# Seven products in the gate/up stage: P1 kept in SBUF, P2 and P4 on fresh PSUM banks, another order of products and gathers

## The chip, the core and the metric

One core of a Trainium2 chip runs the whole kernel. The metric is the device time of one execution in microseconds; a smaller time is better. The engines are named as in the profile: PE (TensorE), DVE (VectorE), ACT (ScalarE), POOL (GpSimd, which here only issues gathers) and SP (which issues the plain transfers).

## What is computed

64 sequences of 32 rows and 512 features pass through a gated MLP in which each sequence has its own low-rank adapter (rank 16), and then through a small matrix chosen by a condition. Cut to what matters:

```python
def lora_add(base, inp, A, B):
    t = einsum('bri,bni->bnr', A[lora_indices], inp)
    return base + einsum('bor,bnr->bno', B[lora_indices], t) * 0.5
gate = lora_add(einsum('bnh,fh->bnf', x, W_gate), x, A_gate, B_gate)   # F = 1376
up   = lora_add(einsum('bnh,fh->bnf', x, W_up),   x, A_up,   B_up)
act  = silu(gate) * up
x = x + lora_add(einsum('bnf,hf->bnh', act, W_down), act, A_down, B_down)
x = x + einsum('bct,bcd->bdt', x, weights[condition])
```

## The kernel before, in words

The rows are cut into 16 tiles of 128, and two tiles make a pair: pairs 0 to 7. Every fp32 operand is split into a high part (ACT, helper `hi`, L503) and a low part (DVE, helper `lo`, L758; L762 for the adapters' B), and a product is three fp32r matmuls: high by high, high by low, low by high.

A first stage works pair by pair on gate and up. Their 1376 columns are three sections of 352, 512 and 512. A unit is a section s of a tile t, in the order (0,0), (0,1), (1,0), (1,1), (2,0), (2,1), so units 0 to 5. For a unit PE writes a gate bank and an up bank, adds the adapter's part (`lora`, or `lora_half`, 2 matmuls for each of the two banks), ACT takes silu of the gate (L585), DVE multiplies by up (L867) and turns the result into `staging` (L875), and SP spills it to DRAM.

Pairs 0 and 1 are plain. Pairs 2 to 7 treat sections 1 and 2 of both tiles as a 2 by 2 block product and use seven products instead of eight (Strassen-Winograd): P1 to P7, each for gate and for up, 6 matmuls a matrix, 12 in all. Sums of the inputs (`sum_x`, DVE; split by `split_s`) and of the weights (the forms t1 to t4, split in pairs 1 and 2 by `split_forms`) feed them; sums of the results (`add_u3`, L835, and `add_u7`, L841) give units 3 and 5. There are four bank sets (a gate and an up bank each). Before, the order on PE in a fast pair (L1207) is: `base` of unit 0, lora of unit 5 of the previous pair, `base` of unit 1, lora 0, P7 (set 2), lora 1, P1 (set 0), P2 onto set 0 with lora 2, P6 (set 3), P5 (set 3), P4 (set 0) with lora 3, P3 (set 3) with lora 4. ACT copies P1 from set 0 to set 3 (`copy_p1`, L557) before P2 may write, and P7 from set 2 to `e_sb` (`copy_p7`).

All queues are written out by hand and run in order: `fast_pair` of ACT (L606), of DVE (L908) and of PE (L1207), and `pair` of POOL (L462). A step waits on semaphores, so a late step holds up everything behind it on its engine. In each pair DVE ends with `add_u7`, `split_b(2,0)`, `split_a` for the next pair, gating of unit 3, `split_x`, `split_b(2,1)` and `sum_x` for the next pair. It begins the next with gating of unit 4, `split_s`, and then for each tile t the chain that lora 0 and lora 1 need: `mask_t` (L851) and a turn (L856), ACT's `split_t`, DVE's `split_t`, `split_b(0,t)`.

POOL gathers each adapter's A rows (`a_raw`, four gathers a tile, one buffer a tile, free when `split_a` of that tile is done) and B rows (`b_raw`, one gather a unit, one buffer a tile, free when the `split_b` before is done). Before, in pair pr (L462): B of unit (1,0), two of A for pair pr+1, B (1,1), two of A, B (2,0), B (2,1), then B (0,0) of pair pr+1, two gathers of A for pair pr+2, B (0,1), two of A.

The second stage (`down`, L1346) runs 16 tiles through the down projection. Its first tile needs the last adapter product of pair 7, `split_a_dn(0)` and `split_actT(0)` on ACT and DVE; the down weights are split by `split_down` in between.

Of the kernel before, what the change touches and what calls it, by code (L numbers as in the profile page):

```python
# [5 lines left out]
F32 = mybir.dt.float32  # L6
# [5 lines left out]
P = 128  # L12
# [46 lines left out]
def build(nc, x, xT, w_gate, w_up, w_down, a_gu_rows, a_dn_rows, b_rows0, b_rows1, b_rows2, b_dn_rows, mix_rows,  # L59
# [4 lines left out]
    with ExitStack() as ctx:  # L64
# [22 lines left out]
        e_sb = [sb(f"e_sb{m}", [P, 512]) for m in MATRICES]  # L87
        act = [sb(f"act{i}", [P, 512]) for i in range(2)]
# [14 lines left out]
        a_dn_raw = [sb(f"a_dn_raw{e}", [P, TILE_SEQS, A_DN]) for e in range(2)]  # L103
# [40 lines left out]
        ps_down = [[banks[1], banks[4]], [banks[0], banks[3]]]  # L144
# [59 lines left out]
        u7_ready = sem("u7_ready")  # L204
        wide_done = sem("wide_done")
# [217 lines left out]
        def _(pool):  # L423
# [19 lines left out]
            def two_of_a(pr, t, half):  # L443

                q0, q1 = 2 * half, 2 * half + 2
                if pr < PAIRS:
                    gather_a(pr, t, q0, q1)
                else:
                    gather_a_dn(t, q0, q1)

            def first_pair():
# [6 lines left out]
                for t in range(2):  # L458
                    gather_b(1, 0, t)
                    two_of_a(2, 0, t)  # L460

            def pair(pr):  # L462
                for t in range(2):
                    gather_b(pr, 1, t)
                    two_of_a(pr + 1, 1, t)
                for t in range(2):
                    gather_b(pr, 2, t)
                if pr + 1 < PAIRS:
                    for t in range(2):
                        gather_b(pr + 1, 0, t)  # L470
                        two_of_a(pr + 2, 0, t)
# [29 lines left out]
        def _(sc):  # L501
# [77 lines left out]
            def silu(pr, k):  # L579
# [3 lines left out]
                sc.wait_ge(gate_done[t], NS * pr + s + 1)  # L583
# [860 lines left out]
```

## Time and profile before

| | us |
|---|---|
| median of 3 runs | 457.27 |
| the runs | 456.36, 457.29, 457.27 |
| the profiled execution | 457.12 |
| its span, first to last instruction | 455.3 |

The span is what the trace shows; some 1.8 us of the profiled execution's time lie around it. Each engine has its share of busy time; a wait of an engine is put down to what released it. The two fast pairs that are looked at most closely are pair 2, which begins at 82.94 us, and pair 3, which begins at 123.94 us; pair 4 begins at 157.00 us.

### The profile page before, as it was taken

What the parts mean: (1) busy time and instruction counts of PE and PEld (TensorE: products, weight loads), DVE (VectorE), ACT (ScalarE), POOL (GpSimd) and SP (SyncE); (2) the same over time, 40 slices, a digit from 0 to 9 for tenths busy, and PEclk for the clock granted to TensorE, in tenths of its full rate; (3) what the DMA queues carried; (4) which work ended last, traced back from release to release, by engine and by line L of the source; (5) the groups of instructions that cost most, each with busy time, mean ns of one, the idle gap of its engine ahead of it and who ended that gap; (6) DMA issues with size and microseconds to landing.
All of it is one profiled execution on the core that took longest, in us unless ns stands there. A gap on an engine that the chain in (4) does not pass through costs nothing.

```text
span 455.3 us, 6952 instructions
## 1 busy us (share of the span) xinstructions
PE 437.0 (96%) x2465; PEld 392.9 (86%) x2465; DVE 336.9 (74%) x621; ACT 212.0 (47%) x396; POOL 222.7 (49%) x212
## 2 busy tenths in 40 slices
PE   4989999986999999999999999899999999999997
PEld 4968888865898898888888888799999999999996
DVE  5779698786885876875975876986766676676665
ACT  6655334438246345444444445825434545433441
POOL 3773752251353453551551561577776566666210
PEclk9999999998999999999999999999999999999999
DMA  8956663363477476464474579778766676656621
GB/s 256 380 198 172 211 162 101 90 199 86 126 194 193 97 189 180 121 198 147 132 208 127 141 218 360 216 183 229 201 182 193 193 217 195 177 175 175 170 87 46
DMA packets 93426, 81.11 MB, mean 178 GB/s; under 512 B 50928, under 2 KB 75888, under 8 KB 93392
## 3 DMA queue, kind: packets, MB, share of 16 engines
q1 hardware_dynamic: 80304, 43.60, 33.7%
q0 software_dynamic: 12800, 36.98, 27.6%
q8 instruction: 19, 0.31, 0.3%
q10 hardware_dynamic: 288, 0.10, 0.1%
q14 instruction: 15, 0.12, 0.1%
HBM read 65.18 MB, written 15.47 MB: 177 GB/s over the span
## 4 chain that ended last, share of the span: by engine, by line
PE 83%; DVE 8%; DMA 3%; ACT 2%; issue 2%; POOL 1%; SPq 0%; DVEq 0%; ACTq 0%
PE bank L1278 27%; PE bank L1174 8%; PE bank L1175 8%; PE bank L1176 8%; PE bank L1129 7%; PE bank L1130 6%; PE bank L1131 6%; PE bank L1196 3%; PE bank L1197 3%; DMA b_raw<-in_b_rows,rows 3%; PE bank L1308 2%; PE bank L1288 2%; DVE wd L758 2%; DVE b_gu L762 1%; POOL a_raw L425 1%
## 5 line engine op out<-in xcount | busy, mean ns | idle before, releaser
L1278 PE MATMUL bank<-wd,actT_hi 128*128 128x288 f32 x660 | 114.3, 295 | 1.7 <-DVE actT_lo L758 1.6
L425 POOL DMA_INDIRECT b_raw<-in_b_rows,rows x48 | 48.5, 1010 | 125.8 <-DVE b_gu L762 122.7
L1278 PEld LDWEIGHTS bank<-wd,actT_hi 128*128 128x128 f32 x660 | 97.3, 189 | 3.7 <-issue 2.5
L425 POOL DMA_INDIRECT a_raw<-in_a_gu_rows,rows x64 | 66.2, 1034 | 25.9 <-issue 19.2
L425 POOL DMA_INDIRECT a_dn_raw<-in_a_dn_rows,rows x64 | 68.4, 1069 | 19.5 <-issue 19.5
L762 DVE SCALAR_TENSOR_TENSOR b_gu<-b_raw,low_rows,b_gu 128x1024 fp32r<-128x1024 f32 (+1 forms) x48 | 56.0, 1167 | 24.2 <-ACT b_gu L503 24.2
L1278 PE MATMUL bank<-wd,actT_lo 128*128 128x288 f32 (+1 forms) x330 | 70.7, 296 | 0.0
L503 ACT ACTIVATE b_gu<-b_raw 128x1024 fp32r<-128x1024 f32 (+1 forms) x48 | 46.2, 963 | 18.2 <-DMA b_raw<-in_b_rows,rows 16.9
L1278 PEld LDWEIGHTS bank<-wd,actT_lo 128*128 128x128 f32 (+1 forms) x330 | 53.0, 188 | 0.0
L585 ACT ACTIVATE act<-bank 128x512 f32<-128x512 f32 (+1 forms) x48 | 26.2, 547 | 41.2 <-PE bank L1197 41.2
L1196 PE MATMUL bank<-b_gu,tT_hi 128*128 128x512 f32 (+1 forms) x96 | 35.8, 374 | 1.9 <-DVE b_gu L762 1.9
L758 DVE TENSOR_TENSOR actT_lo<-actT_raw,actT_hi 128x1280 fp32r<-128x1280 f32 (+1 forms) x32 | 27.0, 885 | 14.4 <-ACT actT_hi L503 12.6
L867 DVE TENSOR_TENSOR act<-act,bank 128x512 f32<-128x512 f32 (+1 forms) x48 | 30.1, 628 | 9.1 <-PE bank L1197 6.8
L1197 PE MATMUL bank<-b_gu,tT_lo 128*128 128x512 f32 (+1 forms) x96 | 35.5, 371 | 0.0
L875 DVE STREAM_TRANSPOSE staging<-act 128x512 f32<-128x512 f32 (+1 forms) x48 | 31.4, 655 | 4.0
L1129 PE MATMUL bank<-w_gate_hi,xT_hi 128*128 128x480 f32 (+2 forms) x72 | 27.1, 376 | 7.4 <-DVE w_gate_lo L758 7.4
L503 ACT ACTIVATE tdT_hi<-tdT_raw 128x128 fp32r<-128x128 f32 x16 | 5.0, 311 | 61.7 <-DVE tdT_raw L1033 61.7
L425 POOL DMA_INDIRECT mix_raw<-in_mix_rows,rows x16 | 22.0, 1372 | 22.3 <-DVE mix_lo L758 20.8
L1130 PE MATMUL bank<-w_gate_lo,xT_hi 128*128 128x480 f32 (+2 forms) x72 | 26.8, 372 | 0.0
L425 POOL DMA_INDIRECT b_dn_raw<-in_b_dn_rows,rows x16 | 17.5, 1091 | 19.0 <-PE bank L1176 10.4
L1131 PE MATMUL bank<-w_gate_hi,xT_lo 128*128 128x480 f32 (+2 forms) x72 | 26.7, 371 | 0.0
L503 ACT ACTIVATE actT_hi<-actT_raw 128x1280 fp32r<-128x1280 f32 (+1 forms) x32 | 23.3, 776 | 1.8 <-DMA actT_raw<-actT_dram 1.8
(173 smaller groups left out, 997.6 us busy)
## 6 DMA issues: line engine op xcount, KB each, us to landing
actT_raw<-actT_dram SPq DMA_DIRECT2D x16, 640.0 KB
actT_dram<-staging SPq DMA_DIRECT2D x64, 128.0 KB, 2.9
x_sb<-in_x SPq DMA_DIRECT2D x16, 256.0 KB, 3.7
xT_raw<-in_xT SPq DMA_DIRECT2D x15, 256.0 KB, 2.9
out<-out_sb SPq DMA_DIRECT2D x15, 256.0 KB, 2.0
actT_dram<-staging SPq DMA_DIRECT2D x32, 88.0 KB, 3.4
wd_raw<-in_w_down SPq DMA_DIRECT2D x10, 256.0 KB, 7.8
gu_landing<-in_w_gate SPq DMA_DIRECT2D x8, 256.0 KB, 6.4
```

The costliest lines, as they stand in the source:

```text
L425: return pool.indirect_dma_start(dst, None, src, bass.IndirectOffsetOnAxis(ap=rows[:, tile, col:col + 1], axis=0))
L503: return nc.scalar.activation(dst, src, ACT.Copy)
L762: return nc.vector.scalar_tensor_tensor(b, raw, low_rows[:, :], b.bitcast(F32), ALU.mult, ALU.subtract)
L1129: pe.matmul(out_, x_hi, hi, start=(first and k == 0), stop=False)
L1130: pe.matmul(out_, x_hi, lo, start=False, stop=False)
L1131: last = pe.matmul(out_, x_lo, hi, start=False, stop=(stops and k == KH - 1))
L1174: pe.matmul(out_, xs[0], hi, start=(first and j == 0), stop=False, skip_group_check=True)
L1175: pe.matmul(out_, xs[0], lo, start=False, stop=False, skip_group_check=True)
L1176: last = pe.matmul(out_, xs[1], hi, start=False, stop=(j == 1), skip_group_check=True)
L1196: pe.matmul(out_, tT_hi[t][:, g, :], b, start=False, stop=False, skip_group_check=True)
L1197: pe.matmul(out_, tT_lo[t][:, g, :], b, start=False, stop=True, skip_group_check=True)\
L1278: last = pe.matmul(ps_down[e][half][:, 0:HALF], a[e][0:n, c, :], wd[0:n, c, part, at:at + HALF], start=(c == 0 and i == 0), stop=(c == NC ...
```

## The change

P1 goes to set 3 at once and ACT copies it to an SBUF tile `p1_sb`; P6, P5 and P3 add onto it in PSUM. P2 goes alone to set 0 and P4 alone to set 1. `add_u3` writes an SBUF tile `u3_sb`. A new DVE step `add_wide` (four adds of 128x512 a pair) adds the bank of unit 2 to `p1_sb` and the bank of unit 3 to `u3_sb`; silu and the gate product of units 2 and 3 then read SBUF. The order of products is now P1, lora 1, P7, P2, P6, lora 2, then P4 and P5 in turn for gate and up, lora 3, P3, lora 4. On POOL the four A gathers for tile 0 of pair pr+2 come ahead of B (0,0) of pair pr+1, and two of tile 1 ahead of B (0,1). `a_dn_raw` now shares memory with `a_raw` and `xT_raw`, with waits for it. In the second stage POOL waits for a `down` before it gathers the next `b_dn`, and the two bank pairs of `down` are exchanged.

```diff
-            return (0, 1, 0, 0, 3, 2)[k]
+            return (0, 1, 0, 1, 3, 2)[k]
 ...
+            def next_a(pr, t, q0=0, q1=TILE_SEQS):
+                if pr < PAIRS:
+                    gather_a(pr, t, q0, q1)
+                elif t == 0:
+                    for both in range(2):
+                        pool.wait_ge(a_ready[both], PAIRS)
+                    gather_a_dn(0, q0, q1)
+            def gathers_ahead(pr):
+                next_a(pr + 2, 0)
+                gather_b(pr + 1, 0, 0)
+                next_a(pr + 2, 1, 0, 2)
+                gather_b(pr + 1, 0, 1)
+                next_a(pr + 2, 1, 2, TILE_SEQS)
             def pair(pr):
-                for t in range(2):
-                    gather_b(pr, 1, t)
-                    two_of_a(pr + 1, 1, t)
-                for t in range(2):
-                    gather_b(pr, 2, t)
+                for s in range(1, NS):
+                    for t in range(2):
+                        gather_b(pr, s, t)
+                        if pr == PAIRS - 1 and s == 1:
+                            pool.wait_ge(s_ready, FAST)
+                            gather_a_dn(1, 2 * t, 2 * t + 2)
                 if pr + 1 < PAIRS:
-                    for t in range(2):
-                        gather_b(pr + 1, 0, t)
-                        two_of_a(pr + 2, 0, t)
+                    gathers_ahead(pr)
 ...
                 gather_a_dn(m)
+                pool.wait_ge(down_done, m - 1)
                 gather_b_dn(m - 1)
 ...  ACT, fast_pair
                 silu(pr - 1, 4)
                 if first:
+                    split_b(pr, 0, 0)
                     split_forms(2, 4)
                 split_s(pr)
-                split_b(pr, 0, 0)
+                if not first:
+                    split_b(pr, 0, 0)
 ...
                 split_b(pr, 1, 0)
+                copy_p1(pr)
+                silu(pr, 1)
                 if first:
                     split_forms(4, 6)
                 copy_p7(pr)
-                silu(pr, 1)
-                copy_p1(pr)
 ...  DVE
+            def add_wide(pr, k):
+                t = UNITS[k][1]
+                for i, m in enumerate(MATRICES):
+                    if k == 2:
+                        ve.wait_ge(p1_copied, fast(pr, i))
+                    else:
+                        ve.wait_ge(u3_ready, fast(pr, i))
+                    ve.wait_ge((gate_done, section_done)[i][t], NS * pr + 2)
+                    sum_ = (p1_sb, u3_sb)[t][i][:, :]
+                    nc.vector.tensor_tensor(sum_, ps[m][t][:, :], sum_, ALU.add).then_inc(wide_summed, 1)
 ...  DVE, fast_pair, after gating(pr, 0) and split_b(pr, 1, 0)
-                if first:
-                    split_forms(4, 6)
                 gating(pr, 1)
                 if first:
-                    split_forms(6, 8)
-                split_b(pr, 1, 1)
-                gate(pr, 2)
+                    split_forms(4, 8)
+                else:
+                    split_b(pr, 1, 1)
                 add_u3(pr, 0)
-                turn(pr, 2)
                 add_u3(pr, 1)
+                if first:
+                    split_b(pr, 1, 1)
+                add_wide(pr, 2)
                 if not last:
                     split_x(pr + 1, 0)
+                gating(pr, 2)
                 add_u7(pr, 0)
+                split_b(pr, 2, 0)
                 add_u7(pr, 1)
-                split_b(pr, 2, 0)
+                if last:
+                    split_down(0, 4)
+                add_wide(pr, 3)
                 if not last:
                     split_a(pr + 1, 0)
                     split_a(pr + 1, 1)
-                else:
-                    split_down(0, 4)
                 gating(pr, 3)
 ...  PE, fast_pair
                 lora(pr, 0)
+                pe.wait_ge(act_ready, NU * (pr - 1) + 5)
+                for m in MATRICES:
+                    product(ps[m][3][:, :], xT_hi[0], xT_lo[0], 0, "b11", m, True).then_inc(p1_done, 1)
+                lora(pr, 1)
                 pe.wait_ge(s_ready, pr - PLAIN + 1)
                 ...
                 for i, m in enumerate(MATRICES):
                     pe.wait_ge(p1_copied, fast(pr, i))
-                    p2 = product(ps[m][0][:, :], xT_hi[0], xT_lo[0], 1, "b21", m, False)
-                    lora_half(ps[m][0][:, :], 0, i, PIECE)
-                for m in MATRICES:
                     product(ps[m][3][:, :], s_hi[0], s_lo[0], 0, "t2", m, False).then_inc(p6_done, 1)
+                lora(pr, 2)
+                pe.wait_ge(act_ready, NU * pr + 2)
                 for i, m in enumerate(MATRICES):
-                    pe.wait_ge(w_ready, GU_PIECES + 5 + i)
+                    pe.wait_ge(w_ready, GU_PIECES + 7 + i)
+                    p4 = product(ps[m][1][:, :], xT_hi[1], xT_lo[1], 1, "t4", m, True)
                     pe.wait_ge(u3_ready, fast(pr, i))
                     product(ps[m][3][:, :], s_hi[1], s_lo[1], 1, "t1", m, False).then_inc(p5_done, 1)
 ...
+                lora(pr, 3)
                 for i, m in enumerate(MATRICES):
                     pe.wait_ge(u7_ready, fast(pr, i))
                     p3 = product(ps[m][3][:, :], s_hi[0], s_lo[0], 1, "b22", m, False)
+                p3.then_inc(s_used, 1)
+                lora(pr, 4)
```

## Rows read from the trace of the kernel before

**Rows 1.** The page, part 1: busy time, share, instructions of PE.
```profile
PE 437.0 (96%) x2465; PEld 392.9 (86%) x2465; DVE 336.9 (74%) x621; ACT 212.0 (47%) x396; POOL 222.7 (49%) x212
```
**Rows 2.** Waits of PE, whole span: us in total, times, longest us.
```profile
PE bank L1174 <- ACT bank L503: 3.7, 1, 3.7
PE bank L1196 <- DVE b_gu L762: 1.9, 2, 1.4
PE bank L1278 <- DVE actT_lo L758: 1.6, 2, 1.4
```
**Rows 3.** Windows: us, busy PE, PEld, DVE, ACT, POOL (x), granted clock, DMA, GB/s.
```profile
82.94:123.94 41.00, 35.43 (x158) 29.39 (x157) 32.38 (x48) 20.77 (x31) 13.28 (x14) 0.96 0.41 119
106.00:110.00 4.00, 4.00 (x11) 3.18 (x12) 2.11 (x3) 2.71 (x4) 0.00 (x0) 0.57 0.54 138
123.94:157.00 33.06, 33.06 (x158) 28.38 (x157) 24.61 (x41) 14.93 (x24) 13.68 (x14) 1.00 0.61 161
```
**Rows 4.** Timeline of PE in pair 2: start us, us, what [idle before <- releaser].
```profile
94.49 0.43 PE L1196 MATMUL bank<-b_gu,tT_hi 128*128 128x352 f32 x1 [1.44 <-DVE b_gu L762]
98.57 0.43 PE L1196 MATMUL bank<-b_gu,tT_hi 128*128 128x352 f32 x1 [0.46 <-DVE b_gu L762]
105.93 0.59 PE L1174 MATMUL bank<-b_gate_hi,xT_hi 128*128 128x512 f32 x1 [3.68 <-ACT bank L503]
```
**Rows 5.** Groups by form, pairs 2 to 7: busy us, mean ns | idle before.
```profile
L758 DVE TENSOR_TENSOR t_gate_lo<-gu_landing,t_gate_hi 128x1024 fp32r<-128x1024 f32 x2 | 2.4, 1223 | 0.8 <-ACT t_gate_hi L503 0.8
L503 ACT ACTIVATE t_gate_hi<-gu_landing 128x1024 fp32r<-128x1024 f32 x2 | 2.1, 1060 | 0.0
L762 DVE SCALAR_TENSOR_TENSOR b_gu<-b_raw,low_rows,b_gu 128x1024 fp32r<-128x1024 f32 x24 | 30.7, 1279 | 19.5 <-ACT b_gu L503 19.5
```
**Rows 6.** Timeline of pair 3, ACT, DVE and PE: the steps ahead of lora 1.
```profile
123.77 0.42 DVE L816 TENSOR_TENSOR xT_raw<-xT_raw 128x256 f32<-128x256 f32 x1
126.66 0.78 ACT L503 ACTIVATE b_gu<-b_raw 128x704 fp32r<-128x704 f32 x1
129.07 0.42 ACT L503 ACTIVATE tT_hi<-tT_raw 128x256 fp32r<-128x256 f32 x1 [1.63 <-DVE tT_raw L856]
129.52 0.43 DVE L758 TENSOR_TENSOR tT_lo<-tT_raw,tT_hi 128x256 fp32r<-128x256 f32 x1 [0.48 <-ACT tT_hi L503]
129.86 0.95 DVE L762 SCALAR_TENSOR_TENSOR b_gu<-b_raw,low_rows,b_gu 128x704 fp32r<-128x704 f32 x1
133.98 0.95 DVE L762 SCALAR_TENSOR_TENSOR b_gu<-b_raw,low_rows,b_gu 128x704 fp32r<-128x704 f32 x1
137.07 0.39 PE L1176 MATMUL bank<-t_up_hi,s_lo 128*128 128x512 f32 x1
137.30 0.32 PE L1196 MATMUL bank<-b_gu,tT_hi 128*128 128x352 f32 x1
```
**Rows 7.** Timeline of DVE and POOL late in pair 3.
```profile
149.94 0.70 DVE L841 TENSOR_TENSOR bank<-bank,e_sbup 128x512 f32<-128x512 f32 x1 [0.66 <-PE bank L1176]
152.10 1.15 POOL L425 DMA_INDIRECT b_raw<-in_b_rows,rows  x1 [7.14 <-DVE b_gu L762]
153.55 0.95 POOL L425 DMA_INDIRECT a_raw<-in_a_gu_rows,rows  x1 [0.30 <-issue]
154.81 0.94 POOL L425 DMA_INDIRECT a_raw<-in_a_gu_rows,rows  x1 [0.31 <-issue]
```
**Rows 8.** B gathers at 152.10, 190.24 and 168.35: us from issue to landing.
```profile
DMA to landing us min/median/max: 3.8/3.8/3.8
DMA to landing us min/median/max: 4.3/4.3/4.3
DMA to landing us min/median/max: 5.6/5.6/5.6
```
**Rows 9.** Timeline of DVE and PE, end of pair 7 and first down tile.
```profile
283.99 2.49 DVE L758 TENSOR_TENSOR wd<-wd_raw,wd 128x512 fp32r<-128x512 f32 x4
291.72 0.50 PE L1278 MATMUL bank<-wd,actT_hi 128*128 128x288 f32 x2 [1.39 <-DVE actT_lo L758]
```

More of the change, by code:

```diff
@@ L75, in build @@
         staging = [sb(f"staging{s}", [P, n // BLOCK, 2, BLOCK]) for s, (_, n) in enumerate(SECTIONS)]
+        with ExitStack() as down:
+            a_dn_raw = [sb(f"a_dn_raw{e}", [P, TILE_SEQS, A_DN], F32, down) for e in range(2)]
         a_raw = [sb(f"a_raw{t}", [P, TILE_SEQS, A_GU]) for t in range(2)]
+        xT_raw = [sb(f"xT_raw{t}", [P, KH * P]) for t in range(2)]
         b_raw = [sb(f"b_raw{t}", [P, 2 * 512]) for t in range(2)]
         b_gu = [sb(f"b_gu{t}", [P, 2 * 512], F32R) for t in range(2)]
-        xT_raw = [sb(f"xT_raw{t}", [P, KH * P]) for t in range(2)]
         xT_hi = [sb(f"xT_hi{t}", [P, KH * P], F32R) for t in range(2)]
@@ L87, in build @@
         e_sb = [sb(f"e_sb{m}", [P, 512]) for m in MATRICES]
+        p1_sb = [sb(f"p1_sb{m}", [P, 512]) for m in MATRICES]
+        u3_sb = [sb(f"u3_sb{m}", [P, 512]) for m in MATRICES]
         act = [sb(f"act{i}", [P, 512]) for i in range(2)]
@@ L143, in build @@
         ps = {"gate": ps_gate, "up": ps_up}
-        ps_down = [[banks[1], banks[4]], [banks[0], banks[3]]]
+        ps_down = [[banks[0], banks[3]], [banks[1], banks[4]]]
         ps_mix = banks[2]
@@ L244, in bank_set, with in_sbuf, sums @@
                 return SETS if (pr, k) == (0, SETS) else k % SETS
-            return (0, 1, 0, 0, 3, 2)[k]
+            return (0, 1, 0, 1, 3, 2)[k]
         def fast(pr, i):
             return 2 * pr + i + 1 - 2 * PLAIN
+        def in_sbuf(pr, k):
+            return pr >= PLAIN and k in (2, 3)
+        def sums(pr, k, i):
+            return 4 * (pr - PLAIN) + 2 * (k - 2) + i + 1
         def own_cols(m, s):
@@ L582, in silu @@
                 at = gate_at(s, t)
[L583 removed]
+                if in_sbuf(pr, k):
+                    sc.wait_ge(wide_summed, sums(pr, k, 0))
+                    src = (p1_sb, u3_sb)[t][0][:, :]
+                else:
+                    sc.wait_ge(gate_done[t], NS * pr + s + 1)
+                    src = ps_gate[bank_set(pr, k)][:, at:at + n]
                 reached(sc, act_turned, NU * pr + k - 1)
[L585 to L586 removed]
+                nc.scalar.activation(act[k % 2][:, 0:n], src, ACT.Silu).then_inc(silu_ready, 1)
             def plain_pair(pr):
@@ L625, in fast_pair @@
                 split_b(pr, 1, 1)
-                silu(pr, 2)
                 if not last:
                     split_x(pr + 1, 0)
+                silu(pr, 2)
                 split_b(pr, 2, 0)
@@ L914, in fast_pair @@
                 split_t(pr, 0)
-                split_b(pr, 0, 0)
+                if not first:
+                    split_b(pr, 0, 0)
                 gating(pr - 1, 5)
```

56 lines of the change are left out of this document (21 added, 35 removed).

## The prediction

> **What bounds the kernel now.** I read the page's busy shares first, then what PE waited for, then the stretches between the starts of the fast pairs, and last the timelines where PE stood. PE is busy for 437.0 of the 455.3 us [rows 1], so only its waits can be won. The list of waits names few in the stages that the change touches: 3.7 us for ACT's copy of P1, 1.9 us for the split of an adapter's B (two times), 1.6 us at the start of the down stage [rows 2]. By stretches, pair 3 takes 33.06 us and PE is busy in all of them; pair 2 takes 41.00 [rows 3]. The reader is to see that the 7.94 us between the two are all that this stage can give. They are three waits in pair 2, of 1.44, 0.46 and 3.68 us [rows 4], a little lost at each restart, and a granted clock of 0.57, near the 1.2 GHz level, in the 4.0 us after the longest one [rows 3], worth 4.0 x 0.43 = 1.7 us. Pairs 4 to 7 repeat pair 3. The matmuls are the same in number and shape after the change, so a pair without waits still takes 33.06 us.
>
> **Pair 2.** Three things move here. First, the split of B (0,0) goes ahead of the split of the t3 forms. The wait of 1.44 us at lora 0 stays: DVE still has to do that split (0.95, [rows 6]), the two forms (1.22 each), the split of the sums and the masking before the adapter's T is ready. This is one serial chain in another order, and I leave lora 0 where it was, at 94.5 us. Second, P1 comes between lora 0 and lora 1, as P7 did, so lora 1 comes at 98.7 us against 98.57 [rows 4]. Third, P1 goes to an idle set and its copy stands ahead of the four form splits t1 and t4, so P2 no longer waits for it and the 3.68 us and the slow clock disappear. What is late next is `add_u3`: on DVE it now follows all four forms. A form takes ACT 1.06 and then DVE 1.22 us, in turns [rows 5], 2.33 a round with the handovers. After lora 1's split DVE gates units 0 and 1 and splits one B (about 3.3 us in all); the first form ends at 103.2 and the fourth at 103.2 + 3 x 2.33 = 110.2. P5 for gate is ready to run at 109.9 and starts at about 110.9. From there DVE is late: `add_wide`, the gating of unit 2, a B split (1.28, [rows 5]) and the two `add_u7` cost P3 another 0.65 and 0.4 us. Waits of pair 2 after: 1.6 + 0.7 + 0.9 + 0.65 + 0.4 and 0.3 at restarts, about 4.6 us in place of 7.94. Gain 3.3. Bounds: 1.0, if the chain on DVE is slower than I count, and 5.6, if only the first two waits stay.
>
> **Pairs 3 to 7, DVE alone.** They have no waits to win. `add_wide` puts four DVE operations of 0.70 us into each pair (the nearest row is `add_u7`, also one PSUM and one SBUF input [rows 7]). Two of them, and the later place of P5, push `sum_x` from 0.2 us before the next pair's start to about 1.9 us after it. In pair 3 `sum_x` began at 123.77 and the split for lora 1 ended at 134.93, 11.2 us later [rows 6]. Lora 1 falls due at 137.30, 13.36 after the pair's start. 1.9 + 11.2 = 13.1, so this alone is still hidden, with 0.3 us to spare. DVE's 24.61 busy us in a pair [rows 3] become some 27.4, so it doesn't become the bound as a whole.
>
> **Pairs 3 to 7, the gathers.** Here I expect the loss. B (0,0) of the next pair was issued by POOL at 152.10, 4.9 us before that pair began. After the change four gathers of A stand ahead of it, and they may not begin before `split_a` of tile 0 has left their only buffer. DVE does that after the last `add_u7` and two operations of `add_wide`. Counted from the start of this `add_u7`, U (149.94 in pair 3 [rows 7]): three operations at 0.62 start to start (four take 2.49 [rows 9]), then 0.69 for `split_a`: 2.55. POOL wakes 0.27 later, four gathers at 1.26 (153.55 to 154.81 [rows 7]) make 5.04, so B (0,0) is issued at U + 7.9. It lands L later. L was 3.8 and 4.3 for this form, and 5.6 for a wider one straight behind two gathers of A [rows 8]; I take 4.5, nearest to the rows of the same form, with a little for the four ahead of it. From landing to lora 1 the chain is: ACT's split of B to the start of its split of T 0.68, 0.45 to DVE's split of T, 0.34 to the split of B (0,0) at 129.86, and from there 5.1 us to the end of the split of B (0,1) [rows 6], 6.5 in all. ACT splits B (0,0) ahead of T in its queue, so T waits behind the gather. Lora 1 is ready at U + 7.9 + 4.5 + 6.5 = U + 18.9. PE comes to it sooner. In pair 3 the next pair began at 157.00, U + 7.06; P4 (12 matmuls at 0.23, 137.07 to 137.30 [rows 6]; 2.72) is now done before, so U + 4.34, and lora 1 is 13.36 later: U + 17.7. Wait 1.2 us in each pair. B (0,1), behind two more gathers of A, lands when this chain is about where it is needed and adds nothing. With L = 3.8 the wait is 0.5, with 5.6 it is 2.3. Since each pair hands its lateness only to the next pair's own start, this comes back every time: 3 x 1.2 for pairs 4 to 6. For pair 3, DVE comes late out of pair 2 and passes on about 1.3 more: 2.5. For pair 7, POOL waits for both tiles' `split_a` (0.6 later) before four gathers of `a_dn`: 1.8. Sum 7.9; bounds 4.4 (L = 3.8) and 13.4 (L = 5.6).
>
> **From pair 7 to the down stage.** After the last product P5, DVE has two things more ahead of unit 3 than before: four splits of the down weights now stand there with `add_wide`. From the end of P5: 0.2 to `add_u7`, 0.62, 2.49 for four `wd` [rows 9], 1.24 for `add_wide`, two operations of gating that wait for a silu 1.5 (three steps of about 0.6, the silu partly beside `add_wide`), and the last split of B 1.28: 7.3. PE is ready for it after two loras and P3, 4.54: it waits 2.8, where before it waited nothing. `a_dn` and `actT` come right behind and leave PE a second wait of 1.6, about what was there before (1.39, at 291.72 [rows 9]). Loss 2.9, bounds 2.0 and 4.6; the upper one has the clock falling once more, 1.7.
>
> **Moved, and costed at nothing.** The copies of P1 and P7 keep their length; ACT is busy for only 14.93 of the 33.06 us of a pair [rows 3]. The exchanged banks and the later wait for P7 in `split_down` are reached before ACT gets there. The new wait on POOL in the down stage holds the gathers of `b_dn`, `mix` and the next `a_dn` behind it, but these are used more than one tile of `down` later.
>
> **The sum** against the profiled execution: 457.1 - 3.3 + 7.9 + 2.9 = 464.6. The median of the runs is 457.27, 0.15 above, so the same number stands for it. A change of 0.2%, 0.9 us, is about what a measurement of this kernel can tell from none.
>
> **Rivals.** (1) Not slower: the gathers land in time. It decides at one point: if B (0,0) has landed 6.8 us after the pair's start, 3.3 after its issue, lora 1 never waits; pairs 3 to 7 stay at 33.06 and the time is 457.1 - 3.3 + 2.9 = 456.7. For it speaks that no wait of PE in pairs 3 to 7 is for B before the change; against it that 3.8 is the shortest of the rows of this form [rows 8].
> The Trainium skill (DMA: Bandwidth & Descriptors, section on the anatomy of one DMA on the GpSimd path) puts such a transfer at 2.0 us plus its bytes over 436 GB/s; for 128 rows of 704 fp32 that is 2.8 us, an estimate from that page. By that rule the B would be in time, and this rival would hold. The rows above disagree with it by 1 us and more.
> (2) Faster: DVE keeps up in pair 2 too, which then drops to about 35.4 us (gain 5.6), the gathers are in time, and ACT and DVE hide half of the change of stage: 457.1 - 5.6 + 1.4 = 452.9. Against it speaks the alternation of ACT and DVE on four forms, which nothing in the change shortens.
> (3) Much slower: POOL's new wait in the down stage becomes the bound, with 1 us in each of 13 tiles: 464.6 + 13 = 477.6. A gather has the whole of the next tile there, which speaks against it.
> (4) The change doesn't do what it says: P6 waits for P1's copy as P2 did, because ACT stands in front of it waiting for B (1,0). Then pair 2 keeps 41.0 us: 467.9. B (1,0) was late before because its buffer was; the earlier split frees it sooner.
>
> **Chances.** Forecast 0.68, rival 1 0.14, rival 2 0.08, rival 3 0.04, rival 4 0.06. Of rival 1 half lies within 0.2% and most of the rest below. Below 456.0 I leave 0.11, above 470.0 0.07; the range 456.0 to 470.0 takes in the short L with the good pair 2 and the long one. Faster by over 0.2% 0.12, within 0.2% 0.10, slower 0.78.
>
> **What would show it.** Right: pair 2 takes 37 to 38 us with a clock of 1.00; PE's list of waits has lora 1 (L1196 for DVE's b_gu) in every pair from 3 to 7, 0.5 to 2 us each; ACT's split of B 128x704 waits for the gather, which it never did from pair 2 on; the last lora before the down stage waits 2 to 3 us. Wrong: pairs 3 to 6 at 33.06, or PE waiting for `add_u3` or `add_u7` in every pair.

## The result and the profile after

| | before | after |
|---|---|---|
| median of 8 runs, us | 457.24 | 467.47 |
| lowest and highest | 456.31, 458.12 | 466.50, 468.33 |
| the profiled execution | 457.12 | 468.93 |
| its span | 455.3 | 466.8 |

The change makes the kernel slower: 1.0227 times the time before, interval 1.0212 to 1.0242, or 10.2 us. The forecast was 464.6, with a range of 456.0 to 470.0. The profiled execution of after lies 1.5 us above its median, so the 11.5 us that the traces account for are a little more than the change costs. The time alone would fit rival (4), 467.9, better than the forecast; only the stages below, pair 2 above all, tell the two apart.

The page of after, PE's line of part 1 (busy us, share of the span, instructions). It answers to [rows 1].

```profile
PE 441.9 (95%) x2465; PEld 394.4 (84%) x2465; DVE 349.5 (75%) x645; ACT 209.8 (45%) x396; POOL 228.5 (49%) x212
```

As many matmuls as before. DVE has 24 instructions more, the `add_wide` of six pairs, and 12.6 us. Next, what PE waited for after the change (us in total, times, longest), beside [rows 2]:

```profile
PE bank L1241 <- DVE b_gu L788: 11.1, 12, 2.9
...
PE bank L1241 <- DVE tT_lo L784: 1.5, 1, 1.5
PE bank L1318 <- DVE actT_lo L784: 1.2, 1, 1.2
...
PE bank L1219 <- DVE u_sbgate L860: 0.7, 1, 0.7
```

The 3.7 us for ACT's copy of P1 are gone. In their place stand twelve waits of a lora (L1241) for the split of its B, where there were two. Windows of after: pairs 2, 3 and 4 and the start of the down stage (us, busy PE, PEld, DVE, ACT, POOL, granted clock, DMA share, GB/s), beside [rows 3]:

```profile
83.22:120.83 37.61, 34.46 (x157) 28.04 (x156) 31.11 (x48) 19.84 (x30) 7.99 (x7) 1.00 0.39 111
120.83:156.61 35.78, 33.59 (x157) 28.28 (x156) 27.81 (x46) 14.75 (x26) 14.99 (x16) 1.00 0.55 148
156.61:191.29 34.68, 33.58 (x157) 28.27 (x156) 26.54 (x45) 14.45 (x25) 14.07 (x14) 1.00 0.60 153
302.20:308.00 5.80, 5.80 (x27) 5.80 (x28) 5.70 (x10) 4.76 (x9) 5.19 (x3) 0.57 0.40 118
```

Pair 2 is 3.39 us shorter and at full clock; pairs 3 and 4, which took 33.06 before, are longer. The account of the whole span, from the starts of the stages in PE's timelines:

| stage | before | after | change | forecast |
|---|---|---|---|---|
| up to pair 2 | 82.94 | 83.22 | +0.28 | 0 |
| pair 2 | 41.00 | 37.61 | -3.39 | -3.3 |
| pair 3 | 33.06 | 35.78 | +2.72 | +2.5 |
| pairs 4 to 6 | 99.18 | 104.39 | +5.21 | +3.6 |
| pair 7 to the first down tile | 35.54 | 41.19 | +5.65 | +1.8 and part of 2.9 |
| down stage to the last matmul | 160.13 | 161.11 | +0.98 | rest of 2.9 |
| sum | | | +11.45 | +7.5 |

Every loss is larger than its term; the gain of pair 2 is as forecast.

**One pair, followed.** From pair 3 into pair 4, the timeline of DVE, POOL, ACT and PE:

```profile
152.28 0.70 DVE L878 TENSOR_TENSOR bank<-bank,e_sbup 128x512 f32<-128x512 f32 x1 [0.60 <-PE bank L1221]
152.88 0.68 DVE L872 TENSOR_TENSOR u_sbgate<-bank,u_sbgate 128x512 f32<-128x512 f32 x1
153.48 0.68 DVE L872 TENSOR_TENSOR u_sbup<-bank,u_sbup 128x512 f32<-128x512 f32 x1
154.08 0.68 DVE L784 TENSOR_TENSOR w_gate_lo<-a_raw,w_gate_hi 128x512 fp32r<-128x512 f32 x1
155.03 1.15 POOL L437 DMA_INDIRECT a_raw<-in_a_gu_rows,rows  x1 [8.50 <-DVE w_gate_lo L784]
...
157.74 1.63 POOL L437 DMA_INDIRECT a_raw<-in_a_gu_rows,rows  x1 [0.30 <-issue]
...
160.93 0.95 POOL L437 DMA_INDIRECT b_raw<-in_b_rows,rows  x1 [0.30 <-issue]
...
164.58 0.79 ACT L522 ACTIVATE b_gu<-b_raw 128x704 fp32r<-128x704 f32 x1 [3.13 <-DMA b_raw<-in_b_rows,rows]
...
167.06 0.43 PE L1241 MATMUL bank<-b_gu,tT_hi 128*128 128x352 f32 x1 [0.33 <-DVE b_gu L788]
...
169.00 0.79 ACT L522 ACTIVATE b_gu<-b_raw 128x704 fp32r<-128x704 f32 x1 [2.83 <-DMA b_raw<-in_b_rows,rows]
...
171.47 0.43 PE L1241 MATMUL bank<-b_gu,tT_hi 128*128 128x352 f32 x1 [0.77 <-DVE b_gu L788]
```

The last `add_u7`, two `add_wide`, then the split of A that frees the buffer; four gathers of A; B (0,0) at 160.93, where before it was issued 4.9 us ahead of the pair's start and is now 4.3 us behind it (156.61). ACT stands waiting for the gather, and PE for the split, twice in the pair. The gather itself took 3.6 us from issue to landing (the last number of its line among the DMA issues):

```profile
b_raw<-in_b_rows,rows POOLq DMA_INDIRECT x1, 3.6
```

**The change of stage.** The timeline of DVE from the last `add_u7` to the split of the last B, and of PE's two waits, beside [rows 9]:

```profile
292.46 0.69 DVE L878 TENSOR_TENSOR bank<-bank,e_sbup 128x512 f32<-128x512 f32 x1
293.06 2.48 DVE L784 TENSOR_TENSOR wd<-wd_raw,wd 128x512 fp32r<-128x512 f32 x4
295.47 0.68 DVE L872 TENSOR_TENSOR u_sbgate<-bank,u_sbgate 128x512 f32<-128x512 f32 x1
...
298.28 1.24 DVE L788 SCALAR_TENSOR_TENSOR b_gu<-b_raw,low_rows,b_gu 128x1024 fp32r<-128x1024 f32 x1
299.58 0.50 PE L1241 MATMUL bank<-b_gu,tT_hi 128*128 128x512 f32 x1 [2.87 <-DVE b_gu L788]
302.19 0.58 PE L1318 MATMUL bank<-wd,actT_hi 128*128 128x288 f32 x1 [1.16 <-DVE actT_lo L784]
```

PE waits 2.87 and 1.16 us, and the granted clock is then 0.57 over the next 5.8 us (the window above).

### The profile page after: what moved, and what is told of

The parts are those of the page before. It is cut to its first block, busy times and chain, and to the rows that moved or that the text cites. A ratio compares the mean times of both kernels' runs of the same rounds, so it can differ in the third digit from the quotient of the medians.

```text
span 466.8 us, 6989 instructions
## 1 busy us (share of the span) xinstructions
PE 441.9 (95%) x2465; PEld 394.4 (84%) x2465; DVE 349.5 (75%) x645; ACT 209.8 (45%) x396; POOL 228.5 (49%) x212
## 4 chain that ended last, share of the span: by engine, by line
PE 66%; DVE 11%; POOL 7%; issue 7%; DMA 5%; ACT 3%; SPq 0%; DVEq 0%; ACTq 0%; POOLq 0%
PE bank L1318 29%; POOL a_raw L437 6%; PE bank L1219 5%; PE bank L1221 5%; PE bank L1220 5%; PE bank L1174 5%; PE bank L1175 4%; PE bank L1176 4%; DMA b_raw<-in_b_rows,rows 4%; DVE b_gu L788 2%; PE bank L1348 2%; PE bank L1241 2%; PE bank L1328 2%; PE bank L1242 2%; DVE act L909 1%
## 5 line engine op out<-in xcount | busy, mean ns | idle before, releaser
L1318 PE MATMUL bank<-wd,actT_hi 128*128 128x288 f32 x660 | 115.7, 298 | 1.2 <-DVE actT_lo L784 1.2
L1318 PEld LDWEIGHTS bank<-wd,actT_hi 128*128 128x128 f32 x660 | 98.9, 192 | 3.1 <-issue 1.8
L437 POOL DMA_INDIRECT a_raw<-in_a_gu_rows,rows x64 | 69.8, 1091 | 60.3 <-DVE w_gate_lo L784 35.8
L437 POOL DMA_INDIRECT a_dn_raw<-in_a_dn_rows,rows x64 | 78.8, 1231 | 32.4 <-issue 18.9
L1241 PE MATMUL bank<-b_gu,tT_hi 128*128 128x512 f32 (+1 forms) x96 | 36.8, 383 | 12.6 <-DVE b_gu L788 11.1
L1242 PE MATMUL bank<-b_gu,tT_lo 128*128 128x512 f32 (+1 forms) x96 | 35.5, 370 | 0.0
L1241 PEld LDWEIGHTS bank<-b_gu,tT_hi 128*128 128x128 f32 x96 | 18.0, 188 | 19.5 <-DVE b_gu L788 15.5
L437 POOL DMA_INDIRECT b_dn_raw<-in_b_dn_rows,rows x16 | 15.8, 988 | 34.0 <-PE bank L1318 26.8
L909 DVE TENSOR_TENSOR act<-act,bank 128x512 f32<-128x512 f32 (+1 forms) x36 | 21.8, 607 | 1.0 <-ACT act L610 0.7
L610 ACT ACTIVATE act<-bank 128x512 f32<-128x512 f32 (+1 forms) x36 | 18.9, 528 | 7.6 <-PE bank L1242 7.6
```

What stands on the lines that cost most here:

```text
L437: return pool.indirect_dma_start(dst, None, src, bass.IndirectOffsetOnAxis(ap=rows[:, tile, col:col + 1], axis=0))
L909: nc.vector.tensor_tensor(act[k % 2][:, 0:n], act[k % 2][:, 0:n], up, ALU.mult).then_inc(act_ready, 1)
L1241: pe.matmul(out_, tT_hi[t][:, g, :], b, start=False, stop=False, skip_group_check=True)
L1242: pe.matmul(out_, tT_lo[t][:, g, :], b, start=False, stop=True, skip_group_check=True)\
L1318: last = pe.matmul(ps_down[e][half][:, 0:HALF], a[e][0:n, c, :], wd[0:n, c, part, at:at + HALF], start=(c == 0 and i == 0), stop=(c == NC ...
```

## The experiments

Every kernel was run beside the kernel before on the same chip; that one had medians of 457.4 to 457.8.

### B ahead of A in POOL's list

```diff
             def gathers_ahead(pr):
-                next_a(pr + 2, 0)
                 gather_b(pr + 1, 0, 0)
-                next_a(pr + 2, 1, 0, 2)
+                next_a(pr + 2, 0, 0, 2)
                 gather_b(pr + 1, 0, 1)
-                next_a(pr + 2, 1, 2, TILE_SEQS)
+                next_a(pr + 2, 0, 2, TILE_SEQS)
+                next_a(pr + 2, 1)
```

> The changed kernel with one edit on POOL: B (0,0) and B (0,1) of the next pair are gathered ahead of the A gathers that wait for split_a (B (0,0), two of A, B (0,1), the other six of A). If the late B gathers cost pairs 3 to 7 their time, pairs 4 to 6 fall from 34.7-35.0 us to 33.1-33.4, pair 3 from 35.8 to about 34 (DVE still comes late out of pair 2), and the whole to 458-459.5 us. If the four added adds on DVE and the later P5 are the cause (DVE's own chain to lora 1), pairs 4 to 6 stay above 34.4 and the whole stays at 466-468. In both cases the wait of 2.9 us at the last lora before the down stage and the slow clock after it stay.

Measured: 460.09, ratio 1.0052 (1.0030 to 1.0074). Windows of pairs 2 and 4:

```profile
83.42:122.30 38.88, 34.50 (x157) 28.03 (x156) 32.14 (x49) 19.95 (x30) 13.40 (x13) 1.00 0.47 130
156.31:189.41 33.10, 33.10 (x158) 28.33 (x156) 26.45 (x45) 14.35 (x25) 13.73 (x14) 1.00 0.62 160
```

Pairs 4 to 6 are back at 33.1 and the median is 7.4 us lower: the place of the A gathers is the cause of what these pairs lost. The `add_wide` operations are still in this kernel, so by themselves they cost these pairs nothing. The median is 0.6 above the expected range: pair 2 is 1.3 longer than with the change as it is. With B first only in the lists of pairs 2 to 6, below, it is 37.63 again, so this came from the lists of pairs 0 and 1.

```diff
+                if pr < PLAIN:
+                    next_a(pr + 2, 0)
+                    gather_b(pr + 1, 0, 0)
 ...
+                else:
+                    gather_b(pr + 1, 0, 0)
+                    next_a(pr + 2, 0, 0, 2)
 ...
```

> The changed kernel with the gathers of B ahead of those of A only in the lists that pairs 2 to 6 issue; the lists of pairs 0 and 1 stay as the change has them. Theory: pair 2 keeps its 37.6 us (it was 38.9 with B first everywhere), pairs 4 to 6 take 33.1, pair 3 33.1 to 34, pair 7 to the down stage 38.5; the time is 456.5 to 458. Rival: what pair 2 lost with B first has nothing to do with the lists of pairs 0 and 1, then it is 38.9 again and the time 459 to 460.

Measured: 459.09, ratio 1.0034 (1.0017 to 1.0050). Pair 2 takes 37.63, pair 3 33.98, pairs 4 to 6 33.06, 33.11 and 33.06, pair 7 to the down stage 38.50. Each stage came as expected; the median is 1.1 us above the range, the profiled execution, 458.16, 0.2 above it. What makes its other executions longer was not found.

### Is it their number, or what they stand behind?

The four gathers of A could be slow in themselves, or late because `split_a` stands behind `add_wide` on DVE. First the products: P5 for gate and up ahead of P4, in pairs 3 to 7, which should bring `add_u7` 2.7 us forward.

```diff
 ...  the two products, with their waits, as functions p4 and p5
+                gate_up = list(enumerate(MATRICES))
+                if pr == PLAIN:
+                    steps = [(f, im) for im in gate_up for f in (p4, p5)]
+                else:
+                    steps = [(f, im) for f in (p5, p4) for im in gate_up]
+                for f, im in steps:
+                    f(*im)
```

> The changed kernel with one edit: in pairs 3 to 7 PE does P5 for gate and up and then P4 for gate and up, where they came in turn with P4 first; the gathers keep their order, four of A ahead of B (0,0). Theory: add_u7, and all that follows it on DVE and POOL, moves 2.7 us earlier against PE, more than the 1.2 to 1.8 us that loras 0 and 1 waited together in pairs 4 to 6; these pairs go back to 33.1 to 33.5 us although the gathers stand as they did, and the last lora of pair 7 finds its B ready (pair 7 to the down stage 36.5 to 37.5 in place of 41.2). Time 456 to 459. Rival: the gathers themselves are slow because so many A stand together (queue or transfer), whatever DVE does: pairs 4 to 6 stay at 34.5 or more, only the end of pair 7 gains, time 462 to 465.

Measured: 466.86, ratio 1.0204 (1.0167 to 1.0241). Pairs 4 to 6 stay at 34.61, 34.76 and 34.74: what I had expected failed. DVE and POOL at the end of pair 3 show why:

```profile
152.17 0.69 DVE L878 TENSOR_TENSOR bank<-bank,e_sbup 128x512 f32<-128x512 f32 x1
153.38 0.69 DVE L872 TENSOR_TENSOR u_sbgate<-bank,u_sbgate 128x512 f32<-128x512 f32 x1 [0.52 <-PE bank L1242]
155.54 1.16 POOL L437 DMA_INDIRECT a_raw<-in_a_gu_rows,rows  x1 [9.33 <-DVE w_gate_lo L784]
```

`add_wide` of unit 3 now waits 0.52 us, for PE's L1242: it adds the bank of unit 3, which is not complete before lora 3, and lora 3 comes behind P4 and P5 in either order. `split_a` stands behind it, so the gathers did not move. This wait is not all of it: the last `add_u7` itself began 5.0 us ahead of the next pair in place of 4.3, so it came 0.7 us sooner and not 2.7, since DVE ran without a pause from 146.58 on. The result alone would fit the rival's view of pairs 4 to 6 as well, so the next kernel leaves the products as the change has them and moves `split_a` alone:

```diff
                 split_b(pr, 2, 0)
+                if not last:
+                    split_a(pr + 1, 0)
                 add_u7(pr, 1)
                 if last:
                     split_down(0, 4)
+                else:
+                    split_a(pr + 1, 1)
                 add_wide(pr, 3)
-                if not last:
-                    split_a(pr + 1, 0)
-                    split_a(pr + 1, 1)
```

> The changed kernel with one edit on DVE: split_a of tile 0 comes ahead of the second add_u7 and split_a of tile 1 ahead of add_wide of unit 3; the gathers keep the order of the change, four of A ahead of B (0,0). With P5 ahead of P4 the pairs had stayed at 34.6 to 34.8, since add_wide of unit 3 cannot begin before lora 3 has ended, and split_a stands behind it. Theory: it is this place on DVE that makes the gathers late. Split_a of tile 0 now begins about 2.2 us earlier, all gathers with it, and the waits of loras 0 and 1 (together 1.2 to 1.8 us) go: pairs 4 to 6 take 33.1 to 33.5, pair 3 about 34, pair 7 to the down stage 39 to 40, the time is 459 to 461. Rival: four A gathers together are themselves what delays B (a transfer that queues behind theirs); then pairs 4 to 6 stay above 34.3 and the time at 465 or more.

Measured: 460.03, ratio 1.0054 (1.0039 to 1.0068). The timeline of DVE and POOL, and the window of pair 4:

```profile
150.42 0.68 DVE L784 TENSOR_TENSOR w_gate_lo<-a_raw,w_gate_hi 128x512 fp32r<-128x512 f32 x1
151.11 0.70 DVE L878 TENSOR_TENSOR bank<-bank,e_sbup 128x512 f32<-128x512 f32 x1
...
151.37 0.95 POOL L437 DMA_INDIRECT a_raw<-in_a_gu_rows,rows  x1 [6.74 <-DVE w_gate_lo L784]
...
156.91 0.95 POOL L437 DMA_INDIRECT b_raw<-in_b_rows,rows  x1 [0.30 <-issue]
```

```profile
155.44:188.50 33.06, 33.06 (x157) 28.37 (x156) 26.93 (x45) 14.90 (x25) 13.73 (x14) 1.00 0.60 161
```

Still four A gathers ahead of B (0,0), but B goes out at 156.91, 1.5 us into the pair in place of 4.3, and pairs 4 to 6 take 33.06 each without a wait. So four A gathers ahead of B do not cost these pairs the time by themselves, and with B first a late `split_a` does not either: the loss takes both. Two operations in another place on DVE are worth as much here as another list on POOL. Pair 2 is 0.6 us longer, 38.21: P3 for up waits 0.72 us there for the second `add_u7`, which now stands behind a `split_a`.

### The order of the gathers alone, on the kernel before

The kernel before with its gathers in the order of the change:

```diff
             def pair(pr):
-                for t in range(2):
-                    gather_b(pr, 1, t)
-                    two_of_a(pr + 1, 1, t)
-                for t in range(2):
-                    gather_b(pr, 2, t)
+                for s in range(1, NS):
+                    for t in range(2):
+                        gather_b(pr, s, t)
 ...
+                gathers_ahead(pr)
```

> The kernel before with the changed order of gathers alone: four A gathers ahead of B (0,0), two ahead of B (0,1), nothing else. There split_a ends 2.7 us sooner against the next pair's start, so B (0,0) should land about 6 us into the pair and lora 1, due at 13.36, is ready at about 12.5. If the loss needs both the order and the later split_a: 456.8-458 us, pairs 3 to 6 at 33.1 to 33.3. If the order alone costs what the changed kernel lost: 463-466, pairs 4 to 6 at 34.3 or more.

Measured: 460.81, ratio 1.0077 (1.0052 to 1.0102), 2.8 us above the first expectation and 2.2 below the second. No lora of these pairs waits for its B, but pairs 3 to 6 take 34.42, 33.43, 33.64 and 33.87. In pair 3 PE waits for ACT's copy of P1:

```profile
141.93 0.47 PE L1173 MATMUL bank<-b_gate_hi,xT_hi 128*128 128x512 f32 x1 [1.11 <-ACT bank L502]
```

The late list makes B (1,0) late as well, and there ACT splits B (1,0) ahead of copying P1, for which P2 waits; in pairs 5 and 6 PE's list shows the same wait, 0.30 and 0.53 us. Either kernel pays for these lists, at another place.

### Pair 2: the place of ACT's copy alone

The kernel before with ACT's copies of P7 and P1 ahead of all four last form splits.

```diff
-                if first:
-                    split_forms(4, 6)
                 copy_p7(pr)
                 silu(pr, 1)
                 copy_p1(pr)
                 if first:
-                    split_forms(6, 8)
+                    split_forms(4, 8)
```

> The kernel before with one edit: in pair 2 ACT copies P7 and P1 ahead of all four last form splits, where two of these stood ahead of the copies; no other engine's order is changed and no bank. Theory: the wait of 3.7 us for the copy goes, but the forms come to DVE about 2 us later, and add_u3 stands behind all four of them, a B split and the gating of unit 2: P5 then waits 4 to 6 us for DVE in the place of P2. Pair 2 takes 40 to 43 us, the time is 456.5 to 459.5. Rival: the place of the copy is all that the gain of pair 2 needs, then pair 2 falls to about 37 us and the time to about 453.

Measured: 460.86, ratio 1.0078 (1.0054 to 1.0102). PE at P2 and at P5 of pair 2:

```profile
102.15 0.47 PE L1172 MATMUL bank<-b_gate_hi,xT_hi 128*128 128x512 f32 x1 [0.16 <-ACT bank L503]
114.62 0.76 PE L1172 MATMUL bank<-t_gate_hi,s_hi 128*128 128x512 f32 x1 [5.84 <-DVE bank L833]
```

The wait for the copy falls from 3.68 to 0.16 us and one of 5.84 for `add_u3` takes its place; pair 2 is 43.84 us, 0.8 above the expected range, and the median 1.4 above. The copy's earlier place alone gains nothing; it costs 2.84 us in pair 2. In the changed kernel P5 waits for `add_u3` too, but only 0.71 us; there the sum goes to `u3_sb`, and stands neither behind the gating of unit 2 nor behind the split of B (1,1). These two were not tried apart.

### The change of stage

First the four splits of the down weights on DVE behind the splits that the last lora and the first down tile need:

```diff
                 add_u7(pr, 1)
-                if last:
-                    split_down(0, 4)
                 add_wide(pr, 3)
 ...  behind split_a_dn(0) and split_actT(0)
-            split_down(4, NC)
+            split_down(0, NC)
```

> The changed kernel with one edit on DVE: in pair 7 the four splits of the down weights stand behind the splits of a_dn and actT for the first down tile instead of ahead of add_wide. If these four (2.5 us) hold up the last B split, the wait of 2.9 us at the last lora of pair 7 falls to 0.3-0.6, the down stage begins 1.8-2.5 us sooner, and the granted clock stays at 1.00 there, worth up to 1 us more: 464-465.7 us. If the chain through add_wide and unit 3's gating sets the wait by itself, the wait stays above 2 us and the time at 466.5-468. Pairs 3 to 6 stay at 34.7 to 35.8 either way.

Measured: 467.72, ratio 1.0233 (1.0205 to 1.0261). PE's waits:

```profile
295.91 0.50 PE L1239 MATMUL bank<-b_gu,tT_hi 128*128 128x512 f32 x1 [0.23 <-DVE b_gu L788]
299.00 0.37 PE L1316 MATMUL bank<-wd,actT_hi 128*128 128x288 f32 x1 [1.90 <-DVE wd L784]
310.20 0.37 PE L1316 MATMUL bank<-wd,actT_hi 128*128 128x288 f32 x1 [2.18 <-DVE actT_lo L784]
```

The lora's 2.87 fell to 0.23, as the first expectation had it, but the time stayed in the range of the second, since most of it came back further on: 1.90 for the weights, 2.18 for `actT` of the second tile. Pair 7 to the first down tile is 2.18 us shorter, the down stage 1.74 longer. The clock stays at 1.00 in the first tile and falls behind the wait in the second:

```profile
310.00:314.00 4.00, 3.80 (x19) 3.83 (x20) 2.96 (x10) 1.90 (x6) 3.08 (x4) 0.63 0.92 214
```

With B first in all lists as well:

> Both edits: B first on POOL and the four splits of the down weights after actT on DVE. If the two losses are separate and the rest of the change keeps its gain of 3.4 us in pair 2, the savings add up to 11.5-12.5 us and the time is 454.5-456.5, below the kernel before (457.2). If they are one chain (the late gathers of pair 7 also make the change of stage late), the sum is smaller: 457.5-459.

Measured: 458.73, ratio 1.0027 (1.0011 to 1.0043), with the same two waits, 1.90 and 2.19. The time lies in the range of the second expectation, but not for its reason: the two losses are separate, and what the moved splits save at the lora comes back in the down stage. B first still gains, the moved splits gain 1.4 in the medians.

Then P5 ahead of P4 in pairs 3 to 7, together with B first from pair 2 on:

> The changed kernel with both edits: B first in the lists of pairs 2 to 6, and P5 ahead of P4 in pairs 3 to 7. Theory: the change of stage is set by how late DVE's last steps begin, counted from P5, so 2.6 of the 3 us that the last lora waits go, and this time they are not given back in the first down tile as with the moved splits of the down weights; pair 7 to the down stage 35.5 to 36.5 us, the time 453.5 to 455.5, below both kernels. Rival: as with the moved splits the gain comes back as a wait for actT in the first or second down tile; then 456 to 457.5.

Measured: 459.38, ratio 1.0052 (1.0023 to 1.0081), above both ranges. Pair 7 to the down stage takes 37.39 in place of 38.50:

```profile
290.43 0.50 PE L1248 MATMUL bank<-b_gu,tT_hi 128*128 128x512 f32 x1 [1.54 <-DVE b_gu L795]
293.06 0.37 PE L1335 MATMUL bank<-wd,actT_hi 128*128 128x288 f32 x1 [1.43 <-DVE actT_lo L791]
```

1.1 of the expected 2.6 us: the last `add_u7` of pair 7 began 27.6 us after the pair's start in place of 28.7, no more, because DVE was late already behind the split of B (1,1), for which it stood idle 3.24 us (its gather lands late, while the down weights are loading). The same order made pairs 5 and 6 longer (33.54 and 34.08), where P5 now waited for `add_u3`.

Then, with B first from pair 2 on, P5 first in pair 7 alone, and the splits of the weights in a stretch in which DVE stood idle:

```diff
 ...  ACT and DVE, fast_pair
+                if last:
+                    split_down(0, 4)
                 split_b(pr, 1, 1)
```

> The changed kernel with B first in the lists of pairs 2 to 6 and two edits in pair 7 alone: P5 ahead of P4, and the four splits of the down weights taken ahead of the split of B (1,1) on ACT and DVE, where DVE stood idle for 3.2 us waiting for that B. Theory: the change of stage is set by the sum of DVE's work from the last add_u7 to actT; 2.5 us of it now fill an idle stretch and are not given back later, since nothing is pushed into the down stage: pair 7 to the down stage 35 to 36 us (38.5 with B first alone, 37.4 with P5 first as well), pairs 4 to 6 at 33.1, time 455 to 456.8, below the kernel before. Rival: the weights land too late for that place, the splits hold up B (1,1) and with it add_u3 and P5; then 36.5 to 38 and 457.5 to 459.

Measured: 459.19, ratio 1.0033 (1.0018 to 1.0049). The rival held in its mechanism, and both numbers lie a little above its ranges: ACT waits for the weights, and P5 for `add_u3`.

```profile
272.14 0.63 ACT L529 ACTIVATE wd<-wd_raw 128x512 fp32r<-128x512 f32 x1 [1.19 <-DMA wd_raw<-in_w_down]
279.09 0.47 PE L1226 MATMUL bank<-t_gate_hi,s_hi 128*128 128x512 f32 x1 [2.43 <-DVE u_sbgate L867]
289.50 0.50 PE L1248 MATMUL bank<-b_gu,tT_hi 128*128 128x512 f32 x1 [0.15 <-DVE b_gu L795]
```

2.5 us are saved at the last lora and 2.43 spent at P5: 38.69 in all. Last, the price of `add_wide` there, with B first from pair 2 on:

```diff
-                    nc.vector.tensor_tensor(sum_, ps[m][t][:, :], sum_, ALU.add).then_inc(wide_summed, 1)
+                    n = 128 if (pr, k) == (PAIRS - 1, 3) else 512
+                    nc.vector.tensor_tensor(sum_[:, 0:n], ps[m][t][:, 0:n], sum_[:, 0:n], ALU.add)\
+                        .then_inc(wide_summed, 1)
```

> The changed kernel with B first in the lists of pairs 2 to 6, and in pair 7 the two add_wide of unit 3 add 128 of 512 columns only (this leaves out a part of the sum of that unit). Each then takes some 0.2 to 0.3 us in place of 0.68. Theory: DVE is late from the last P5 on, so the two operations stand on the way to the down stage with their full length: pair 7 to the down stage falls from 38.5 us by 0.7 to 1.0. Rival: the silu and the B split behind them wait for something else; then it stays within 0.2 of 38.5.

Measured (one execution): 458.64; 38.06 in place of 38.50 (and 38.48 with B first in all lists), so 0.44 and not 0.7. DVE:

```profile
285.92 0.28 DVE L880 TENSOR_TENSOR u_sbgate<-bank,u_sbgate 128x128 f32<-128x128 f32 x1
286.12 0.28 DVE L880 TENSOR_TENSOR u_sbup<-bank,u_sbup 128x128 f32<-128x128 f32 x1
286.90 0.69 DVE L918 TENSOR_TENSOR act<-act,u_sbup 128x512 f32<-128x512 f32 x1 [0.50 <-ACT act L617]
```

What the second add gave up, DVE now waits for the silu. Only the first of the two stands on the way; the second lies beside the silu.

### The new structure in pair 2 alone

The steps of the kernel before stand in it as `later_pair`, for ACT, DVE and PE:

```diff
-            return (0, 1, 0, 1, 3, 2)[k]
+            return (0, 1, 0, 1 if pr == PLAIN else 0, 3, 2)[k]
 ...
-                fast_pair(pr)
+                (fast_pair if pr == PLAIN else later_pair)(pr)
```

> The changed structure (P1 in SBUF, fresh banks, add_wide, new order of products) in pair 2 alone; pairs 3 to 7 and the banks of the down stage have the structure of the kernel before, and the gathers of the lists of pairs 2 to 6 have B first. Theory: the change wins 3.4 us in pair 2 and loses everywhere else, so this kernel keeps the one and not the other: pair 2 takes 37.6 us, pair 3 33.1 to 34, pairs 4 to 6 33.06, pair 7 to the down stage 35.5, the time is 453.5 to 455, below both kernels. Rival: what pair 2 gains is owed to the later pairs (DVE comes late out of pair 2 and pair 3 waits for it): pair 3 takes 35.5 or more, time above 456.

Measured: 463.41, ratio 1.0132 (1.0113 to 1.0152), a clear miss. Pair 2 takes its 37.65, pair 7 its old 35.57; but pair 3 takes 38.92, and pairs 4 to 6 33.51, 34.13 and 33.94. The timeline of ACT, PE and POOL:

```profile
138.07 1.06 ACT L529 ACTIVATE b_gu<-b_raw 128x1024 fp32r<-128x1024 f32 x1 [4.76 <-DMA b_raw<-in_b_rows,rows]
...
141.09 0.47 PE L1295 MATMUL bank<-b_gate_hi,xT_hi 128*128 128x512 f32 x1 [3.08 <-ACT bank L529]
...
132.61 0.94 POOL L437 DMA_INDIRECT b_raw<-in_b_rows,rows  x1 [0.30 <-issue]
```

This is the wait of the order-alone kernel: B first puts six gathers of A between B (0,1), issued at 123.55 in this pair 3, and B (1,0), issued at 132.61. With the old products ACT's copy of P1 stands behind that B, and P2 behind the copy. With the new ones P6 is what waits for the copy, two products behind P1, and the same lists cost pairs 4 to 6 nothing. Neither expectation named this; the time and pair 3 lie in the rival's ranges, but DVE's lateness out of pair 2, which the rival names, is not the cause of the 3.08 us. With the lists of the kernel before it wasn't tried, and that the gain of pair 2 can be had alone remains open. None of the kernels is faster than the kernel before; B first from pair 2 on, for one, stands at -3.37 us in pair 2, +0.92 in pair 3 and +2.96 from pair 7 to the down stage.

## Why the prediction was right, and where it was not

**Pair 2** was right, step by step: lora 0 at 94.86 (94.5 plus the 0.28 of a later start), lora 1 at 98.96, the fourth form on DVE done at 110.40 (110.2), P5 at 111.05 (110.9). Only the waits ahead of P3 were smaller. That DVE's forms come due when the copy's wait is gone is what the copy-alone kernel showed, with 5.84 us.

**Pairs 3 to 7, DVE alone**, was right: `sum_x` for pair 4 began 1.9 us after that pair's start, as forecast, and with B first from pair 2 on, pairs 4 to 6 have no wait although `add_wide` is there.

**Pairs 4 to 6**: the mechanism was right (B late behind four A behind `split_a`), the size was not: 1.62, 1.91 and 1.68 for 1.2. Term by term in pair 4, from the last `add_u7`: B issued at 8.65 (forecast 7.9; four A gathers took 5.90 where I had 5.04); landed in 3.6 (forecast 4.5); from there to lora 1 some 6.9 (forecast 6.5). The sum, 19.2, is near the 18.9 forecast, since two errors cancel. PE would have come to lora 1 at 17.7, as forecast, so lora 1 is 1.5 late, and its first matmul takes 0.1 more: the 1.62. (PE's list shows it as two waits, 0.33 at lora 0 and 0.77 at lora 1; at each restart the gaps between starts in its timeline are about 0.26 longer than the wait: 1.10 + 0.52 = 1.62.) The step that failed is the last, that B (0,1) "adds nothing": ACT waited 2.83 us for it, and its split ended some 0.4 us after the T of tile 1 could have been split. With B (0,1) in time the sum would have been some 18.8, an estimate from these rows. A second step was right only by chance: the chain was counted from `add_u7`, while its origin is the end of lora 3, for which `add_wide` waits. In the changed kernel both fall together; P5 first parts them, and there the count failed, as it also took DVE to be free to begin `add_u7` sooner.

**Pairs 3 and 7**: pair 3 +2.72 for 2.5; with B first from pair 2 on 0.92 of it is left, so some 1.8 came from the gathers and 0.9 from DVE's late start (forecast 1.2 and 1.3). In pair 7 loras 0 and 1 cost 1.50 and 0.43 us of waits with 0.53 at restarts, 2.5 for 1.8.

**The change of stage**: DVE's sum from the end of P5 to the last B split was 7.3 us forecast and 7.34 measured (292.18 to 299.52); PE waited 2.87 (2.8) and 1.16 (1.6). In all, with restarts and less the 1.56 of before, 3.15; and 0.98 more in the down stage with the clock at 0.57. Sum 4.1 for 2.9, inside the bounds of 2.0 to 4.6. The upper one had the fall of the clock, which came; no row of before tells beforehand whether it falls (last section). I had both operations of `add_wide` on the way; the narrow add shows that one counts.

**At nothing**: POOL's wait for `down_done` and the exchanged banks cost nothing: with no fall of the clock (P5 first and B first) the down stage took 159.91 us with them, 160.13 without.

**Rivals.** (1) did not hold: it needed B (0,0) landed 6.8 us after the pair's start; it landed at 7.9. It was issued 4.3 us after the start, where the forecast had 3.5, so 2.5 us from issue to landing would have been needed. By the Trainium skill (DMA: Bandwidth & Descriptors, section on the anatomy of one DMA on the GpSimd path) the transfer takes 2.8 us, an estimate; the gather took 3.6 here, and the next one, B (0,1), 4.3, so the trace disagrees with it. (2) needed the gathers in time too. Of (3) nothing showed. (4) did not hold, though its time, 467.9, is nearest to the measured one: P6 never waited for P1's copy, and pair 2 took 37.61.

## What to carry to other kernels

A buffer's refill is as late as the last thing that the splitting engine does before it frees it: before new work goes into an in-order queue, ask which buffer is freed behind it and which transfers stand in line for that buffer. A transfer put first because its engine rests there can make every later transfer of that queue late, also those that nobody moved (here B (0,1) and B (1,0)). And when work moves on an engine that has no slack up to a change of stage, the time can come back at the next thing due from it (here 1.74 of 2.18 us), so count the sum of that engine and not the order.

## What the runs showed of the hardware

- **Landing of one form of gather** (128 rows of B, the tile of 704): 3.6 and 4.3 us in pair 4 [rows 8]. The wider B (1,1) of pair 7 took 7.4 us while the down weights were loading, and ACT waited 3.36 for it.
- **The clock after waits of PE** doesn't follow the length of one wait. After 2.87 and 1.16 us it was 0.57 over 5.8 us; with 2.64 and 1.42 (B first from pair 2 on) it was 0.50, the 1.2 GHz level, for the first 2.8 us of the down stage; with 1.54 and 1.43 it stayed at 1.00. A single wait of 2.43 in pair 7 left it at 1.00, one of 2.23 ahead of the last lora was followed by 0.50 (the narrow add):

```profile
289.60:292.00 2.40, 2.07 (x4) 1.16 (x4) 2.40 (x4) 2.40 (x7) 1.35 (x1) 0.50 0.97 221
```

- **A gather of A** normally takes POOL 0.95 us and 0.30 to the next; some took 1.15 to 1.63 with the same bytes (157.74 above). Why was not looked into.
